# Roots of the first turn's norms on ScalarE and VectorE in place of GpSimd powers, and later rows turned sooner

**Trace summary.** One profiled execution on the slowest core, in us unless ns is written; L12 is line 12 of the kernel. 1 busy time (PEld: TensorE's weight loads), 2 busy tenths in 40 slices (PEclk: granted clock), 3 DMA queues, 4 the chain that ended last, 5 costly groups with the idle time before them and its releaser, 6 DMA issues. The chain is left out here.

```text
span 1777.2 us, 28181 instructions
## 1 busy us (share of the span) xinstructions
PE 1577.1 (89%) x8941; PEld 750.0 (42%) x8941; DVE 1037.9 (58%) x2399; ACT 775.1 (44%) x1364; POOL 592.5 (33%) x597
## 2 busy tenths in 40 slices
PE   5799999999999999999999999995479549888898
PEld 2344444444444434444444444433457434333332
DVE  4455656656566555655566646666623267777775
ACT  3345444445444544545445454442034234444432
POOL 4253451533515335254253451511700231110000
PEclk8799999999999999999999999997589759999999
DMA  3512020220211202102022020002211100000000
GB/s 104 169 34 69 1 69 4 78 69 1 69 28 42 81 1 69 52 18 69 1 69 69 1 69 1 4 1 97 91 47 55 42 15 6 13 12 7 12 6 13
DMA packets 106717, 73.77 MB, mean 42 GB/s; under 512 B 5249, under 2 KB 100761, under 8 KB 106318
## 3 DMA queue, kind: packets, MB, share of 16 engines
q1 hardware_dynamic: 104526, 67.76, 12.6%
q0 software_dynamic: 2048, 4.20, 0.8%
HBM read 24.23 MB, written 47.71 MB: 40 GB/s over the span
## 5 line engine op out<-in xcount | busy, mean ns | idle before, releaser
L741 ACT ACTIVATE P<-S,keyb 128x386 f32<-128x386 f32 (+7 forms) x512 | 296.5, 630 | 375.1 <-PE S L536 375.0
L532 PE MATMUL S<-QT,KT 64*128 64x512 f32 (+5 forms) x1792 | 381.5, 481 | 9.5 <-DVE KT L879 7.3
L1059 POOL TENSOR_TENSOR rn<-nm,half 128x12 f32<-128x12 f32 x128 | 302.0, 2364 | 88.8 <-DVE nm L816 85.4
L1082 POOL TENSOR_SCALAR_AFFINE_SELECT P<-P 128x256 f32<-128x256 f32 (+1 forms) x256 | 155.8, 609 | 527.2 <-ACT P L741 527.1
L914 DVE TENSOR_TENSOR Psum<-Psum,P 128x1796 f32<-128x1796 f32 (+7 forms) x256 | 281.8, 1101 | 38.0 <-PE O L557 18.3
L557 PE MATMUL O<-P,V 128*64 128x512 f32 (+5 forms) x1536 | 255.4, 436 | 3.4 <-POOL P L1082 3.4
L532 PEld LDWEIGHTS S<-QT,KT 64*128 64x128 f32 (+1 forms) x1792 | 159.1, 180 | 199.8 <-issue 190.8
L430 PE MATMUL W<-xT,wts 128*128 128x512 f32 x256 | 144.8, 662 | 9.7 <-DVE QT L875 7.2
L536 PE MATMUL S<-GQ,GK 64*128 64x512 bf16 (+5 forms) x896 | 151.4, 305 | 0.0
L936 DVE TENSOR_TENSOR part<-W,rden 128x512 f32<-128x512 f32 x128 | 82.4, 686 | 92.6 <-PE W L605 92.6
L557 PEld LDWEIGHTS O<-P,V 128*64 128x64 f32 (+1 forms) x1536 | 79.8, 135 | 110.5 <-issue 96.1
(11 more groups left out here) (218 smaller groups left out, 2159.5 us busy)
## 6 DMA issues: line engine op xcount, KB each, us to landing
xg<-zero SPq DMA_DIRECT2D x16, 1216.0 KB, 6.9
yg<-zero SPq DMA_DIRECT2D x16, 1216.0 KB, 10.5
wts<-in_w_qkv SPq DMA_DIRECT2D x16, 384.0 KB, 3.7
gu<-in_gu SPq DMA_DIRECT2D x1, 2816.0 KB, 9.3
xb<-xg SPq DMA_DIRECT2D x40, 64.0 KB, 1.8
yg<-yb SPq DMA_DIRECT2D x40, 64.0 KB, 1.6
X<-in_x SPq DMA_DIRECT2D x4, 512.0 KB, 4.5
wo<-in_w_out SPq DMA_DIRECT2D x16, 128.0 KB, 2.3
```

The source lines that it names most:

```text
L532: nc.tensor.matmul(S[hh][0:m, at + c:at + c + w], KT[d, r, p, jt * P:jt * P + m], QT[d, r, p, Q0[jt] + c:Q0[jt] + c + w], start=True, stop ...
L741: nc.scalar.activation(probs(p, jt)[0:m, hh, 0:n], S[hh][0:m, at:at + n], ACT.Exp, bias=keyb[0:m, r, (2 * p + hh) * NKT + jt:(2 * p + hh) ...
L1059: nc.gpsimd.tensor_tensor(rn[:, c, u], nm[:, c, u], powers, ALU.pow).then_inc(rn_ok, 1)
L1082: nc.gpsimd.affine_select(own, own, [[0, 2], [1, w]], ALU.is_ge, 0.0, base=NNULL if jt == 0 else 0, channel_multiplier=-1).then_inc(cut, 1)
```

**Timings so far.**

| | us |
|---|---|
| TensorE busy in the span | 1577.1 (89%) |
| VectorE, ScalarE, GpSimd busy | 1037.9, 775.1, 592.5 |
| preparation of turn 0, up to the first score matmul | 66.82 |
| granted clock of TensorE, 30 to 40, 40 to 50, 50 to 60, 60 to 70 us | 0.60, 0.91, 0.67, 0.50 |
| granted clock, 80 to 120 us | 1.00 |
| ScalarE's only table load before the first exp, at 10.49 us | 1.28 |

**Reference program.**

```python
def _l2norm(t):
    return t / jnp.maximum(jnp.linalg.norm(t, axis=-1, keepdims=True), 1e-12)
...
xn = (x - mu) * jax.lax.rsqrt(var + LN_EPS) * gamma
q = (xn @ w_q).reshape(b, n, HEADS, DIM_HEAD).transpose(0, 2, 1, 3)
...
q = _l2norm(q) * q_scale
k = _l2norm(k) * k_scale
sim = jnp.einsum('bhid,bhjd->bhij', q, k) * ATTN_SCALE
```

**Change tried.** For turn 0 alone, ScalarE takes the square root of all 48 clipped values of a half at once (`flat`), and VectorE bounds it, takes the reciprocal `y`, multiplies by 1.5 - 0.5*v*y*y, and multiplies the query part by its own square sum, seven dependent operations. GpSimd does no powers in turn 0. The split into parts (`parts`) of turn 0 stands at steps 5b and 10a in place of 9b and 12b. ScalarE runs a one-element square root at its start and a one-element exp before turn 0. The laps of rows of halves 4 to 7 stand at earlier steps on all three engines. Turns 1 to 15 are computed as before.

```diff
--- before.py
+++ after.py
@@ -239,6 +239,7 @@
             nm = sb("nm", [P, 2, 4, 3 * HG], F32, sc)
             rn = sb("rn", [P, 2, 4, 3 * HG], F32, sc)
             powers = half[:].rearrange("p a n -> p (a n)")[:, 64 - 2 * HG:64 + HG]
+            flat, warmed = sb("flat", [P, 4, 4 * 3 * HG], F32, sc), sb("warmed", [P, 1], F32, sc)
             rres = sb("rres", [P, 2, 4, 2 * HG], F32, sc)
             ee = sb("ee", [P, 4, 4, HG], F32, sc)
             R = sb("R", [P, TT, 2 * HG, 3], BF16, sc)
@@ -269,6 +270,7 @@
             out_mm, out_ev = s1("out_mm"), [s1(f"out_ev{i}") for i in range(2)]
             sq_ok, bd_ok, rn_ok, r_ok, e_ok = s1("sq_ok"), s1("bd_ok"), s1("rn_ok"), s1("r_ok"), s1("e_ok")
             tab_ok, nk_ok, nv_ok = s1("tab_ok"), s1("nk_ok"), s1("nv_ok")
+            flat_ok, step_ok, warm = s1("flat_ok"), s1("step_ok"), s1("warm")
             qk, exp_ok, cut, pv, add_ok, ot_ok = s1("qk"), s1("exp_ok"), s1("cut"), s1("pv"), s1("add_ok"), s1("ot_ok")
 
             summed, x_sum = s1("summed"), s1("x_sum")
@@ -317,9 +319,9 @@
                 return CREDIT + 6 * t + 3 * p + j
 
             AHEAD = 4
-            AT_LAPS = {6: (2, 3), 9: (4, 5), 13: (6, 7)}
-            DVE_LAPS = {4: (2, 3), 9: (4, 5), 13: (6, 7)}
-            ACT_LAPS = {7: (2, 3), 10: (4, 5), 14: (6, 7)}
+            AT_LAPS = {6: (2, 3), 8: (4, 5), 9: (6, 7)}
+            DVE_LAPS = {4: (2, 3), 6: (4, 5), 8: (6, 7)}
+            ACT_LAPS = {7: (2, 3), 8: (4, 5), 10: (6, 7)}
 
             def half_of(h):
 
@@ -760,6 +762,14 @@
                         if s == NKT:
                             pair_out(t, 0)
 
+                def first_roots(c):
+
+                    act.wait_ge(prep_ev[BANK[TURNED[c]]], emptied(0, TURNED[c]))
+                    if c:
+                        act.wait_ge(step_ok, 7)
+                    hold(act)
+                    nc.scalar.activation(flat[:, 0], nm[:, c].rearrange("p u n -> p (u n)"), ACT.Sqrt).then_inc(flat_ok, 1)
+
                 def settled(h):
 
                     act.wait_ge(xnt_mm, h + 1)
@@ -773,6 +783,8 @@
                     nc.scalar.activation(to, S[h % 2][:, 0:CH].rearrange("p (b n) -> p b n", b=NB), ACT.Copy,
                                          scale=gam[:, 0:1]).then_inc(xnt_ok, 1)
 
+                act.wait_ge(consts, 1)
+                nc.scalar.activation(warmed[:], half[:, 1, 0:1], ACT.Sqrt).then_inc(warm, 1)
                 act.wait_ge(ld_f, 32)
                 settled(0)
                 settled(1)
@@ -783,8 +795,13 @@
                         src = O[:, 0:H * NNULL].rearrange("p (g h k) -> p g h k", g=2 * NG, h=2)
                         for hh in range(2):
                             nc.scalar.copy(nkT[hh * DH:(hh + 1) * DH], src[hh * DH:(hh + 1) * DH, :, hh, :]).then_inc(null_te, 1)
+                    for c in range(2):
+                        if AT[TURNED[c]][:-1] == str(s):
+                            first_roots(c)
                     for h in ACT_LAPS.get(s, ()):
                         settled(h)
+                act.wait_ge(warm, 1)
+                nc.scalar.activation(warmed[:], half[:, 1, 0:1], ACT.Exp).then_inc(warm, 1)
                 turn(0, 0, True)
                 for i in range(TURNS // 2 - 1):
                     turn(2 * i + 1, 1, True)
@@ -815,6 +832,30 @@
                     nc.vector.tensor_copy(nm[:, c, :, 2 * HG:].rearrange("p u (a b) -> p u a b", a=2), w[:, :, 0:4:2, 2:4])
                     nc.vector.tensor_scalar(nm[:, c, :, 0:2 * HG].rearrange("p u (j h) -> p u j h", j=4), w[:, :, :, 0:2], 1e-24, None,
                                             ALU.max).then_inc(prep_ev[BANK[k]], 1)
+
+                def first_roots(c):
+
+                    y, a_, b_ = flat[:, 1], flat[:, 2], flat[:, 3]
+                    v, out = nm[:, c].rearrange("p u n -> p (u n)"), rn[:, c].rearrange("p u n -> p (u n)")
+                    k = 7 * c
+                    dve.wait_ge(flat_ok, c + 1)
+                    nc.vector.tensor_scalar(b_, flat[:, 0], 1e-15, None, ALU.max).then_inc(step_ok, 1)
+                    dve.wait_ge(step_ok, k + 1)
+                    nc.vector.reciprocal(y, b_).then_inc(step_ok, 1)
+                    dve.wait_ge(step_ok, k + 2)
+                    hold(dve)
+                    nc.vector.tensor_tensor(a_, y, v, ALU.mult).then_inc(step_ok, 1)
+                    dve.wait_ge(step_ok, k + 3)
+                    nc.vector.tensor_tensor(b_, a_, y, ALU.mult).then_inc(step_ok, 1)
+                    dve.wait_ge(step_ok, k + 4)
+                    nc.vector.tensor_scalar(a_, b_, -0.5, 1.5, ALU.mult, ALU.add).then_inc(step_ok, 1)
+                    dve.wait_ge(step_ok, k + 5)
+                    nc.vector.tensor_tensor(out, y, a_, ALU.mult).then_inc(step_ok, 1)
+                    dve.wait_ge(step_ok, k + 6)
+                    nc.vector.tensor_tensor(rn[:, c, :, 2 * HG:], rn[:, c, :, 2 * HG:], nm[:, c, :, 2 * HG:],
+                                            ALU.mult).then_inc(step_ok, 1)
+                    dve.wait_ge(step_ok, k + 7)
+                    dve.sem_inc(rn_ok, 4)
 
                 def vals_out(n, r, j):
 
@@ -886,7 +927,9 @@
                             rows_out(n, c)
                         if AT[TURNED[c]] == at:
                             norms_out(n, c)
-                    if at == "9b":
+                            if n == 0:
+                                first_roots(c)
+                    if at == ("9b" if n else "5b"):
                         parts(n, 0)
                     for j in range(4):
                         if AT[VALS[j]] == at:
@@ -897,7 +940,7 @@
                         for j in range(4):
                             if AT[SPREAD[c][j]] == at:
                                 scale(n, r, c, j)
-                    if at == "12b":
+                    if at == ("12b" if n else "10a"):
                         parts(n, 1)
 
                 def add(t, p, jt):
@@ -1061,7 +1104,7 @@
                 def prepare(n, s):
 
                     for c, u, at in ((0, 0, 4), (0, 1, 5), (0, 2, 6), (0, 3, 7), (1, 0, 8), (1, 1, 9), (1, 2, 9), (1, 3, 10)):
-                        if s == at:
+                        if s == at and n:
                             root(n, c, u)
                     if s == 11:
                         null_values(n)
```

**Estimate beforehand.** The prediction took the preparation before the first scores as the bound, with TensorE nearly always busy afterwards. Roots at 50.7 us, split by 53.4 and scores near 63 us, 4 us earlier, gave 1774.8 us, range 1771.5 to 1777.8.

**Effect.** About level: a run takes 0.37% less time than it did.

| | median us | runs | lowest to highest |
|---|---|---|---|
| before | 1779.15 | 8 | 1776.77 to 1779.83 |
| after | 1772.13 | 8 | 1770.61 to 1775.04 |

The ratio is 0.9963 (95% interval 0.9953 to 0.9973), so the kernel is 0.37% faster, by 4.8 to 8.4 us. The profiled execution of after took 1771.45 us with a span of 1769.7 us; the one of before had 1777.2 us.

The account below looks back on a forecast made before the run.

Parts of the forecast that it names:

- the change acts only before the first attention turn: Whole kernel: code from the first score matmul, at 66.82 us before the change, stays as it was.
- whatever moves its start moves the end one for one: From the first score matmul on: a moved start moves the end equally, since TensorE is nearly always busy afterwards.
- the second batch of powers is on the path: Before turn 0: GpSimd's 9.06 us batch, ending at 54.2 us, leads through VectorE's split and row work to the edges.
- The 6.6 us that it named as saved on each batch: Roots of each half: the new chain saves 6.6 us against GpSimd's powers, not all of it reaching the end.
- a root batch costs 2.4 us: New root chain: one small ScalarE operation and seven dependent VectorE steps take 2.4 us, judged by the split's 1.87 us.
- the norms are clipped near 48.2 us: Second half's norms on VectorE: clipped near 48.2 instead of 44.8 us, with roots ready at 50.7 instead of 54.2 us.
- the value copy that waits behind the first roots: Copy freeing a bank for the second projection: comes 0.8 us later, as the first root chain stands ahead of it.
- the rows that move ahead: Row turns of 2.1 us a pair, ahead of two value copies and the second norms' copy: roughly 1.1 and 2 us.
- First scores near 63 us, 4 us earlier: First attention turn: scores start near 63 us, after spreads and edges' turn as long as before, without 2.1 us of row turns.
- the copy and the split: VectorE behind the second half's roots: bank copy and split, now ahead of the first half's root copy, end at 53.4 us.
- The predicted time, 1774.8 us: Whole kernel: 1774.8 us, range 1771.5 to 1777.8; chance of faster 0.58, within 0.2% 0.38, slower 0.04.
- The way to slower: Between root and copy, three 1.28 us table loads; under first scores, half clock 4.6 us longer: 1783 us; slower 0.04.

**Why the prediction was right, and where its sum was off.**

The main cause: the first scores start 4.6 to 5.3 us sooner (61.56 and 62.21 us in two traces, 66.82 before), since VectorE's queue, which was the path together with TensorE's turns, was cleared. Both later laps (normalising and turning rows of the later sequences) now run before the second half's norms are clipped, and both splits (of the roots into parts) before the first half's spreads; the roots allow the latter, as they are ready at 49.22 us where GpSimd's second batch ended at 54.22 us. No part does it without the others: the roots and the sooner splits without the laps gave first scores at 66.79 us, the laps alone 65.44 us, and roots and laps with the splits at their old steps 66.14 us. With everything from the first square sums on held back by 5.9 us in the changed kernel, the first scores came 6.3 us later and the time was 1778.21 us against 1772.11 us: the start is passed on to the end about one for one. The rest of the 7.0 us, about 2 us, shows in the traces as granted clock behind the first scores.

**That the change acts only before the first attention turn, and that whatever moves its start moves the end one for one.** Right for the start in the changed kernel: the run just told shows it. It is not the whole difference between the two kernels: that run started its scores 1.7 us later than the kernel before, and took no longer (1778.21 against 1778.58 us).

**That the second batch of powers is on the path.** This step was wrong, for a wait that was not there. In the kernel before GpSimd's second batch ended at 54.22 us, and VectorE came to the split that reads it at 55.03 us, straight from other work and without idle time: the batch had 0.8 us to spare. With the roots moved to ScalarE and VectorE and the laps left where they were, the first scores came at 66.79 us and the time was 1780.82 us against 1778.15 us before: no gain. The batch comes onto the path only when the laps leave it. With the laps moved and the powers left on GpSimd, VectorE waited 2.6 us for the batch, the first scores came at 65.44 us and the time was 1774.77 us. The whole change gives the 5.3 us. The forecast came near all the same, since it added up the new chain with the laps already out of it and did not subtract what the batch had cost. The 6.6 us that it named as saved on each batch are not what was gained.

**That a root batch costs 2.4 us.** Right: from 46.93 us (norms clipped) to 49.22 us is 2.3 us. The length of the split, seven dependent steps in 1.87 us, was a good measure for it.

**That the norms are clipped near 48.2 us.** Here the sum was off: measured 46.93 us, and 47.61 us in a second trace. The prediction named 0.8 us for the value copy that waits behind the first roots and 1.1 and 2 us for the rows that move ahead, 3.9 us in all, and moved the norms by 3.4. The projections behind that copy began at 35.31 us against 33.64 us; 0.62 us of this had come before the roots (first square sums at 27.84 against 27.22 us), so the copy cost 1.05 us. From the end of the projections to the clipped norms it took 5.5 us before and 7.4 us in both traces of the changed kernel: the rows cost 1.9 us where 3.1 were named. The prediction also let the projections take as long as before. They took 5.86 us before, 4.20 us in the first trace of the changed kernel, at a granted clock of 1.00 from 34 to 42 us, and 5.65 us in the second, at 0.72. So two terms were mis-sized: the rows, by 1.2 us, and the pace of the projections, which differs from one execution to the next.

**First scores near 63 us, 4 us earlier.** Measured 61.56 and 62.21 us. The sooner norms of the step above went on through the copy and the split, which ended at 51.86 us where 53.4 was forecast. From there to the first scores it took 9.7 us, where the forecast had 9.6.

**The predicted time, 1774.8 us.** Measured 1772.13 us, inside the range of 1771.5 to 1777.8 us; 7.0 us gained where 4.2 were forecast. The missing 2.8 us are 0.8 to 1.4 us of sooner start, as above, and clock behind it. The full clock came back sooner after the first scores, so that the first exp was 5.90 us sooner where the first scores were 5.26 us sooner. Around the start of the second turn, from 136 to 142 us, the kernel before had a granted clock of 0.72 and the changed one 1.00, and the lead grew from 5.89 to 7.33 us there. The prediction's sum priced no clock behind the start. That the time fell inside its range although it credited a wait that was not there, and left out this clock, is in part luck.

**The way to slower: tables loaded anew, three times 1.28 us on the path, and a longer half clock under the first scores.** It did not happen: there are two loads, at 0.95 and 58.42 us, and none between a root and the copies around it. The half clock under the first scores did not last longer either, but shorter.

What stays open: why the clock falls around the start of the second turn in some kernels and not in others. From 136 to 142 us it was 1.00 in all four traces that have the whole change, two of them with a later start (68.55 and 66.18 us). It was 0.72 in the kernel before and in the kernels without the laps or with the splits at their old steps, and 0.85 with the laps alone. One trace each does not separate the kernel from chance. Open too is why single kernels lie off their start by 2 to 4 us. The kernel with the laps alone was 3.4 us faster with 1.4 us of sooner start; the one with the roots and the splits, but without the laps, 2.7 us slower with none (95% interval 0 to 3.4 us); one with TensorE idle for 5.25 us right ahead of the first scores was 9.1 us slower than the changed kernel for 4.6 us of later start (its spread was wide, 1777.12 to 1786.33 us). Their median clocks were 0.934, 0.930 and 0.930, so the clock goes along with it. Why more of their turns fall into half clock in one kernel than in another, no run isolates.

**What to carry to other kernels.**

Before a long operation on a slow engine is replaced, look in the trace whether anything waits for its result. Here nothing waited for 9.06 us of powers, and taking them away alone gained nothing; it paid once the other work between the same two points was moved as well. When the shortened chain then sits in one engine's queue, the order in that queue decides: here the place of two splits of 1.9 us was worth 3.9 to 4.6 us of start. Gains of some tenths of a per cent in a kernel bound by TensorE need the granted clock of every execution beside the time, since it can add or take as much: here one short fall of the clock was worth 1.4 us.

**What the runs showed of the hardware.**

- GpSimd took 9.0 us for powers of 48 columns in four pieces. ScalarE's square root of the same 48 columns took 0.24 us and VectorE's reciprocal 0.45 us, six more small VectorE steps about 0.2 us each, all dependent, 1.9 us from first start to last end.
- A switch of ScalarE's table cost 1.28 us and no gap beyond it.
- Of two executions of one kernel the same eight projections took 4.20 us in one and 5.65 us in the other, by the level of TensorE's clock: the granted clock from 34 to 42 us was 1.00 in the one and 0.72 in the other. Under the first scores the half clock (1.2 GHz) ended about 3 us after their start in the changed kernel (61.56 us; full pace at 65.18 us) and more than 5 us after it in the kernel before (66.82 us; granted clock 0.50 until 72 us). Around the start of the second turn it fell for a short while in the kernel before (0.72 from 136 to 142 us) and not in the changed one (1.00). The first scores ran at half clock with 5.25 us of idle TensorE right ahead of them (2.17 us for four) and without (2.08 us). The Trainium skill, page "TensorE: Matmul & The Clock Gate", section "What's actually happening", says that the window in which the gate looks at TensorE's activity runs freely and is not reset by the kernel's start, so that the point of a transition varies from run to run. The traces agree that the point varies, by the 4.20 and 5.65 us; why it does, they do not show.
